# An expert layer with W1 as the stationary operand, its blocks copied to fixed buffers for each pair of tiles

## The chip, the core and the metric

One core of a Trainium2 chip runs the program. The metric is the device time of one execution in microseconds (us). The engines are TensorE (PE, with its weight loads apart as PEld), VectorE (DVE), ScalarE (ACT), GpSimd (POOL) and SyncE (SP). Sixteen DMA engines carry what SP's queue (hardware_dynamic) and POOL's queue (software_dynamic) ask for.

## What is computed

Cut to what matters, for x of 12500 rows and 256 columns:

```
z0 = layernorm(x);  G = zeros(256, 256) with G[src, dst] = edge_weight   (212500 edges; pairs above 255 fall away)
x  = x + z0 @ G
xn = layernorm(layernorm(x)) * gamma + beta
w  = softmax over the two largest of (xn @ Wr + br), of 8 experts
y  = sum over the 8 experts e of  w_e * ( gelu(xn @ W1[e] + b1[e]) @ W2[e] + b2[e] )      W1[e]: 256x512, W2[e]: 512x256
out = x + y
```

## The kernel before, in words

The front part (to about 440 us) reads the edge lists, finds the few edges that count, splits the weights, adds the edge product to x and routes: each row goes with its number, experts and weights into the slots of its two experts in DRAM (`slots`, rows of 260 numbers, lists filled up to pairs of 128-row tiles). The edge lists are the program's first loads (line 343): src and dst as 125 partitions of 1700 numbers each; DVE's first work waits for both (`raw_in`).

Every fp32 weight is kept as a high and a low half (`w1h`, `w1l`, `w2h`, `w2l`), and a product is three: high x high, high x low, low x high. So an operand made on the way (x, h) is also split: ACT copies the high half (`x_high`, `h_high`), DVE subtracts for the low one (`x_low`, `h_low`).

The expert stage goes over 105 pairs of tiles, 210 tiles; a pair belongs to one expert, whose number is read from a table (`experts`, line 76). For a tile, PE

- turns the loaded rows (`turn_z`, line 709: two 128x128 transposes),
- multiplies with x stationary and W1 moving (`up`, line 718: 6 products of 512 columns), giving rows of h,
- after DVE's b1 (`h_bias`) and ACT's Gelu turns h (`turn_h`, line 727: 4 transposes),
- and multiplies with h stationary and W2 moving (`down`, line 736: 12 products of 256 columns).

The order is written out by hand in each engine's `tile_step`: PE does turn_z of tile u+3, up of u+2, turn_h of u+1, down of u. Then DVE adds b2 (`y_bias`), ACT multiplies by the row's weight into `ysb` (`y_scale`, line 1309), and POOL scatters the tile's rows into `out` with an addition (`scatter_add`, line 556). Two pairs can hold the same output row, so the first scatter of a pair waits until both scatters of the pair before have landed (`y_out`):

```
if b == 0:
    for c in range(2):
        ... wait y_out[c], 32 * i + 16 * (u // 2)
```

`meta` (DVE, lines 1113 to 1116) takes row numbers and weights out of the loaded rows into small buffers (`yid`, `ywt`, four of each); it waits until the scatter that last used the buffer has landed. SP loads the next rows (`next_z`, line 451) when the buffer has been turned and `meta` has read it. b1, written to DRAM in the front part, comes back copied to all partitions (line 432, 2 MB), b2 likewise (line 450, 1 MB), both at the start of the expert stage.

## Time and profile before

| | us |
|---|---|
| median of 3 runs | 1201.21 (1200.22 to 1204.14) |
| the profiled execution | 1200.61 |
| its span | 1198.8 |
| PE busy | 1017.1 (85%) |
| DVE, ACT, POOL busy | 807.4, 621.6, 574.8 |

The span runs from the first to the last instruction of the profiled execution; 1.8 us of its time lie outside. Matmuls overlap in the records, so what PE can do is read from the distance between their starts and not from their durations. A scatter or a load has two times: that of the engine that issues it, and the landing, when its semaphore says that the data is there.

### The profile page before, as it was taken

What the parts mean: (1) busy time and instruction counts of PE and PEld (TensorE: products, weight loads), DVE (VectorE), ACT (ScalarE), POOL (GpSimd) and SP (SyncE); (2) the same over time, 40 slices, a digit from 0 to 9 for tenths busy, and PEclk for the clock granted to TensorE, in tenths of its full rate; (3) what the DMA queues carried; (4) which work ended last, traced back from release to release, by engine and by line L of the source; (5) the groups of instructions that cost most, each with busy time, mean ns of one, the idle gap of its engine ahead of it and who ended that gap; (6) DMA issues with size and microseconds to landing.
All of it is one profiled execution on the core that took longest, in us unless ns stands there. A gap on an engine that the chain in (4) does not pass through costs nothing.

```text
span 1198.8 us, 26635 instructions
## 1 busy us (share of the span) xinstructions
PE 1017.1 (85%) x6336; PEld 882.8 (74%) x6337; DVE 807.4 (67%) x2833; ACT 621.6 (52%) x1218; POOL 574.8 (48%) x489
## 2 busy tenths in 40 slices
PE   1483977877977409999999999999999999999994
PEld 0122766766756408999999999999999999999994
DVE  2895767757765525777777777677777777777673
ACT  1344645535545204556555555555565555555552
POOL 2554176566466742444444444444444444444443
PEclk9697878768777658999999999999999999999998
DMA  2345364554543472444444444444444444444443
GB/s 70 89 133 171 88 199 161 190 167 157 176 159 120 145 242 57 76 76 78 75 75 79 75 75 79 75 75 79 75 74 80 72 77 77 74 76 78 75 75 40
DMA packets 107007, 123.32 MB, mean 103 GB/s; under 512 B 12734, under 2 KB 98150, under 8 KB 106728
## 3 DMA queue, kind: packets, MB, share of 16 engines
q0 software_dynamic: 39904, 53.56, 25.6%
q1 hardware_dynamic: 67080, 69.52, 20.8%
q8 instruction: 7, 0.11, 0.0%
q14 instruction: 16, 0.13, 0.0%
HBM read 54.02 MB, written 69.00 MB: 103 GB/s over the span
## 4 chain that ended last, share of the span: by engine, by line
PE 70%; DVE 8%; POOL 7%; issue 6%; DMA 4%; ACT 2%; SPq 1%; DVEq 0%; ACTq 0%; POOLq 0%
PE psum L718 24%; PE psum L736 24%; PE psum L727 7%; POOL slots L538 7%; PE psum L642 4%; PE psum L709 4%; PE psum L630 3%; PE psum L654 2%; DMA slots<-arena_z,pos 1%; DMA arena_x<-in_dst_dram 1%; DMA out_dram<-arena_s,yid 1%; ACT arena_x L1215 1%; DVE bn L836 1%; ACT arena_z L1219 0%; DVE alive L897 0%
## 5 line engine op out<-in xcount | busy, mean ns | idle before, releaser
L556 POOL DMA_INDIRECT out_dram<-arena_s,yid x210 | 328.5, 1564 | 426.2 <-DMA out_dram<-arena_s,yid 311.8
L736 PE MATMUL psum<-w2h,hh 128*128 x840 | 252.8, 301 | 1.7 <-DVE hl L1128 1.7
L538 POOL DMA_INDIRECT slots<-arena_z,pos x196 | 190.1, 970 | 131.4 <-DVE pos L1009 72.3
L736 PE MATMUL psum<-w2h,hl 128*128 x840 | 235.7, 281 | 0.0
L736 PE MATMUL psum<-w2l,hh 128*128 x840 | 235.1, 280 | 0.0
L1128 DVE TENSOR_TENSOR hl<-psum,hh 128x512 fp32r<-128x512 f32 x210 | 145.2, 691 | 128.6 <-PE psum L736 127.8
L718 PE MATMUL psum<-w1h,xh 128*128 x420 | 185.8, 442 | 2.0 <-DVE xl L1122 2.0
L1134 DVE TENSOR_TENSOR arena_z<-psum,arena_x 128x512 f32<-128x512 f32 x210 | 144.8, 690 | 58.0 <-PE psum L718 56.8
L1309 ACT ACTIVATE arena_s<-arena_z,ywt 128x256 f32<-128x256 f32 x210 | 107.4, 511 | 117.5 <-DVE arena_z L1140 112.8
L1177 ACT ACTIVATE hh<-psum 128x512 fp32r<-128x512 f32 x210 | 125.7, 599 | 79.3 <-PE psum L727 79.3
L718 PE MATMUL psum<-w1l,xh 128*128 x420 | 166.5, 396 | 0.0
L718 PE MATMUL psum<-w1h,xl 128*128 x420 | 166.4, 396 | 0.0
L736 PEld LDWEIGHTS psum<-w2l,hh 128*128 128x128 f32 x840 | 160.5, 191 | 0.0
L736 PEld LDWEIGHTS psum<-w2h,hh 128*128 128x128 f32 x840 | 158.2, 188 | 2.3 <-issue 1.2
L736 PEld LDWEIGHTS psum<-w2h,hl 128*128 128x128 f32 x840 | 157.5, 188 | 0.0
L1177 ACT ACTIVATE xh<-psum 128x256 fp32r<-128x256 f32 x210 | 80.8, 385 | 135.9 <-PE psum L709 135.8
L1296 ACT ACTIVATE arena_z<-arena_z 128x512 f32<-128x512 f32 x210 | 131.5, 626 | 7.2 <-DVE arena_z L1134 7.2
L642 PE MATMUL psum<-table,arena_s 128*128 128x256 f32 x392 | 126.2, 476 | 0.1
L727 PE MATMUL psum<-ident,arena_z 128*128 128x128 f32 x840 | 126.1, 273 | 0.0
L727 PEld LDWEIGHTS psum<-ident,arena_z 128*128 128x128 f32 x840 | 105.0, 141 | 28.6
L1122 DVE TENSOR_TENSOR xl<-psum,xh 128x256 fp32r<-128x256 f32 x210 | 87.4, 416 | 46.9 <-ACT xh L1177 28.7
L709 PE MATMUL psum<-ident,arena_s 128*128 128x128 f32 x420 | 80.9, 275 | 29.8 <-DMA arena_s<-slots 29.8
(184 smaller groups left out, 1530.5 us busy)
## 6 DMA issues: line engine op xcount, KB each, us to landing
arena_s<-slots SPq DMA_DIRECT2D x210, 130.0 KB, 2.1
arena_x<-in_x_dram SPq DMA_DIRECT2D x14, 512.0 KB, 5.3
out_dram<-arena_s SPq DMA_DIRECT2D x14, 512.0 KB, 3.5
arena_z<-in_L_ffn_W_dram SPq DMA_DIRECT2D x24, 256.0 KB, 3.0
arena_x<-in_x_dram SPq DMA_DIRECT2D x13, 384.0 KB, 4.5
out_dram<-arena_s SPq DMA_DIRECT2D x13, 384.0 KB
out_dram<-arena_s,yid POOLq DMA_INDIRECT x210, 3.8
slots<-arena_z,pos POOLq DMA_INDIRECT x196
```

The lines of the kernel that those rows point to most:

```text
L538: pool.indirect_dma_start(slots[:, :], bass.IndirectOffsetOnAxis(ap=pos[b][0:n, k, s:s + 1], axis=0), zg[b][0:n, s, :], None).then_inc(sen ...
L556: pool.indirect_dma_start(out[:, :], bass.IndirectOffsetOnAxis(ap=yid[u][:, 0:1], axis=0), ysb[u][:, :], None, compute_op=ALU.add).then_in ...
L642: last = nc.tensor.matmul(bank[2 + q % 2][:, a * D:(a + 1) * D], xT[q % 2][:, a * D + k * P:a * D + (k + 1) * P], table[:, k, :], start=(k ...
L709: last = nc.tensor.transpose(bank[u % 2][:, k * P:(k + 1) * P], zin[u % ZB][:, k * P:(k + 1) * P], ident[:, :])
L718: last = nc.tensor.matmul(bank[2 + b], xs[b][:, k * P:(k + 1) * P], ws[:, bass.ds(e, 1), k, :].rearrange("p a h -> p (a h)"), start=(k == ...
L727: last = nc.tensor.transpose(bank[4 + b][:, k * P:(k + 1) * P], hact[b][:, k * P:(k + 1) * P], ident[:, :])
L736: last = nc.tensor.matmul(bank[6 + b][:, 0:D], hs[:, k * P:(k + 1) * P], ws[:, bass.ds(e, 1), k, :].rearrange("p a h -> p (a h)"), start=( ...
L1128: v.tensor_tensor(hl[:, :], bank[4 + b][:, :], hh[b][:, :].bitcast(F32), ALU.subtract).then_inc(hl_ready, 1)
L1134: v.tensor_tensor(hact[b], bank[2 + b], b1all[:, bass.ds(e, 1), :].rearrange("p a h -> p (a h)"), ALU.add).then_inc(h_added, 1)
L1177: return nc.scalar.activation(out_, in_, ACT.Copy)
L1296: nc.scalar.activation(hact[b], hact[b], ACT.Gelu).then_inc(h_ready, 1)
L1309: nc.scalar.activation(ysb[u % ZB][:, :], ysum[b], ACT.Copy, scale=ywt[u % ZB][:, :]).then_inc(y_ready[b], 1)
```

## The change

A pair of tiles is now one step. The expert's W1, high and low half together (8 KB a partition, 1 MB), is copied by an SP DMA from its place in the store `w1` into one of two fixed buffers `w1s` (`stage_w1`); W1's 128x128 blocks are the stationary operand, and the 256 rows of the pair move. The product comes out with the hidden units on the partitions, so `turn_h` is gone, b1 is a column per block and goes into the Gelu as its bias (`b1T`, loaded in columns in the front part), `h_bias` is gone, and h is split from the result in SBUF, in two halves `q`. The rows of a pair are loaded by one DMA, two neighbouring rows to a partition. ACT scales and POOL scatters twice a pair, as before. The edge lists are each loaded in two parts, 112 and 13 partitions. The buffers of the stage lie over those of the front part, which end before.

```diff
+EPARTS = ((0, 112), (112, EROWS))
...
-ZB = 4
+ZB = 2
+MB = 4
+UN = 4
+TAIL = UN + NPAIR % UN
...
-        w1h = sb("w1h", [P, E, KD, H], F32R)
-        w1l = sb("w1l", [P, E, KD, H], F32R)
+        w1 = sb("w1", [P, E, 2, KD, H], F32R)
+        w1h, w1l = w1[:, :, 0, :, :], w1[:, :, 1, :, :]
...
+        w1s = [sb(f"w1s{i}", [P, 2, KD, H], F32R) for i in range(2)]
+        b2all = sb("b2all", [P, E, D], F32)
+        zin = [sb(f"zin{i}", [P, 2, ROW], F32) for i in range(ZB)]
+        xh = [sb(f"xh{i}", [P, KD * PAIR], F32R) for i in range(2)]
+        xl = [sb(f"xl{i}", [P, KD * PAIR], F32R) for i in range(2)]
+        hact = [sb(f"hact{i}", [P, KH * PAIR], F32) for i in range(2)]
+        hh = [sb(f"hh{i}", [P, KH * PAIR], F32R) for i in range(2)]
+        hl = [sb(f"hl{i}", [P, KH * PAIR], F32R) for i in range(2)]
+        ysum = [sb(f"ysum{i}", [P, 2 * D], F32) for i in range(2)]
+        ysb = [sb(f"ysb{i}", [P, 2, D], F32) for i in range(2)]
...
-                sp.dma_start(raw[i].bitcast(a.dtype), a.rearrange("(p c) -> p c", p=EROWS)).then_inc(raw_in, 16)
+                rows = a.rearrange("(p c) -> p c", p=EROWS)
+                for lo, hi in EPARTS:
+                    sp.dma_start(raw[i].bitcast(a.dtype)[lo:hi, :], rows[lo:hi, :]).then_inc(raw_in, 16)
...
-            with sp.Fori(0, GROUPS // 2 - 2) as i:
+            for u in range(2):
+                turn_over(u, u)
+            sp.wait_ge(bias_out, 16)
+            with nc.allow_non_contiguous_dma(reason="a column for each expert and block"):
+                sp.dma_start(b1T[:, :], b1_dram.rearrange("e (k p) -> p (e k)", p=P)).then_inc(b1_in, 16)
+            with sp.Fori(1, GROUPS // 2 - 2) as i:
...
-            sp.wait_ge(bias_out, 16)
-            sp.dma_start(b1all, b1_dram.rearrange("(a e) h -> a e h", a=1).to_broadcast([P, E, H])).then_inc(b1_in, 16)
...
-                sp.dma_start(zin[u % ZB][:, :], slots[bass.ds(r + P * (u % 2), P), :]).then_inc(z_in[u % ZB], 16)
+                sp.dma_start(zin[u % ZB][:, :, :], slots[bass.ds(r, PAIR), :].rearrange("(p n) d -> p n d", n=2)).then_inc(z_in[u % ZB], 16)
...
+            def stage_w1(i, u):
+                j, b = UN * i + u, u % 2
+                e = sp.value_load(tile_i[0:1, 0, bass.ds(j, 1)], min_val=0, max_val=E - 1)
+                wait_from(sp, h_mm, 2 * (j - 1))
+                sp.dma_start(w1s[b][:, :, :, :].rearrange("p w k h -> p (w k h)").bitcast(F32),
+                             w1[:, bass.ds(e, 1), :, :, :].rearrange("p a w k h -> p (a w k h)").bitcast(F32)).then_inc(w_staged[b], 16)
+            def next_z(i, u):
+                r = pair_row(i, u)
+                sp.wait_ge(zx_mm, UN * i + u - ZB + 1)
+                sp.wait_ge(meta_ready, UN * i + u - ZB + 1)
                 load_z(r, u)
...
+            with sp.Fori(1, NPAIR // UN) as i:
+                for u in range(UN):
+                    next_z(i, u)
+                    stage_w1(i, u)
...
+                j = UN * i + u
+                for n in range(2):
+                    wait_apart(pool, y_ready, 2 * j + n + 1, pool_passed)
+                    if n == 0:
+                        for c in range(2):
+                            if isinstance(i, int):
+                                wait_from(pool, y_out[c], 16 * j)
+                            else:
+                                wait_apart(pool, y_out[c], 16 * j, pool_passed)
+                    pool.indirect_dma_start(out[:, :], bass.IndirectOffsetOnAxis(ap=yid[u % MB][:, n:n + 1], axis=0),
...
+            def up(i, u):
+                j, b = UN * i + u, u % 2
+                pe.wait_ge(w_staged[b], 32 * i + 16 * (u // 2) + 16)
                 pe.wait_ge(xl_ready, j + 1)
-                wait_from(pe, h_added, j - 1)
+                for q in range(2):
+                    wait_from(pe, h_ready, 2 * (j - 2) + q + 1 if isinstance(i, int) else 2 * j + q - 3)
+                    for m in range(2):
+                        hb = 2 * q + m
+                        for k in range(KD):
+                            for w, xs in ((0, xh), (1, xh), (0, xl)):
+                                last = nc.tensor.matmul(bank[2 + 2 * b + q][:, m * PAIR:(m + 1) * PAIR], w1s[b][:, w, k, hb * P:(hb + 1) * P],
+                                                        xs[b][:, k * PAIR:(k + 1) * PAIR], start=(k == 0 and w == 0 and xs is xh),
+                                                        stop=(k == KD - 1 and xs is xl))
+                    last.then_inc(h_mm, 1)
...
+                for n in range(2):
+                    for k in range(KH):
+                        if n == 0 and k % 2 == 0:
+                            pe.wait_ge(hl_ready, 2 * j + k // 2 + 1)
+                        for hs, ws in ((hh[b], w2h), (hh[b], w2l), (hl[b], w2h)):
+                            last = nc.tensor.matmul(bank[6 + b][:, n * D:(n + 1) * D], hs[:, k * PAIR + n * P:k * PAIR + (n + 1) * P],
+                                                    ws[:, bass.ds(e, 1), k, :].rearrange("p a h -> p (a h)"),
+                                                    start=(k == 0 and ws is w2h and hs is hh[b]), stop=(k == KH - 1 and hs is hl[b]))
...
+            def pair_step(i, u, es, left=UN):
                 if left > 2:
-                    up(i, u + 2, es[(u + 2) // 2])
+                    turn_pair(i, u + 2)
                 if left > 1:
-                    turn_h(i, u + 1)
-                down(i, u, es[u // 2])
+                    up(i, u + 1)
+                down(i, u, es[u])
...
+                j, b, r = UN * i + u, u % ZB, u % MB
                 z = zin[b]
-                dve.wait_ge(z_in[b], 16 * (i + u // ZB) + 16)
-                wait_from(dve, y_out[u % 2], 32 * i + 16 * (u // 2) - 16)
-                v.tensor_scalar(second[b][:, :], z[:, D + 1:D + 2], tile_e[:, bass.ds(2 * i + u // 2, 1)], None, ALU.not_equal).then_inc(meta_step, 1)
+                dve.wait_ge(z_in[b], 32 * i + 16 * (u // ZB) + 16)
+                for n in range(2):
+                    wait_from(dve, y_out[n], 16 * (j - 3))
+                wait_from(dve, meta_ready, j)
+                v.scalar_tensor_tensor(out=wadd[:, :], in0=z[:, :, D + 1], scalar=tile_e[:, bass.ds(j, 1)], in1=z[:, :, D + 3],
+                                       op0=ALU.not_equal, op1=ALU.mult).then_inc(meta_step, 1)
+                v.tensor_copy(yid[r][:, :], z[:, :, D])
                 dve.wait_ge(meta_step, j + 1)
-                v.tensor_copy(yid[b][:, :], z[:, D:D + 1])
...
+            def h_low(i, u, q):
+                j, b = UN * i + u, u % 2
+                half = slice(q * 2 * PAIR, (q + 1) * 2 * PAIR)
+                dve.wait_ge(hh_ready, 2 * j + q + 1)
+                v.tensor_tensor(hl[b][:, half], hact[b][:, half], hh[b][:, half].bitcast(F32), ALU.subtract).then_inc(hl_ready, 1)
...
                 if left > 2:
-                    h_bias(i, u + 2, es[(u + 2) // 2])
+                    x_low(i, u + 2)
                 if left > 1:
-                    meta(i, u + 1)
-                    h_low(i, u + 1)
-                y_bias(i, u, es[u // 2])
+                    h_low(i, u + 1, 0)
+                if left > 2:
+                    meta(i, u + 2)
...
+            def gelu(i, u, q, e):
+                j, b = UN * i + u, u % 2
+                act.wait_ge(h_mm, 2 * j + q + 1)
+                wait_from(act, hl_ready, 2 * (j - 2) + q + 1 if isinstance(i, int) else 2 * j + q - 3)
+                for m in range(2):
+                    hb = 2 * q + m
+                    ins = nc.scalar.activation(hact[b][:, hb * PAIR:(hb + 1) * PAIR], bank[2 + 2 * b + q][:, m * PAIR:(m + 1) * PAIR], ACT.Gelu,
+                                               bias=b1T[:, bass.ds(KH * e + hb, 1)])
+                ins.then_inc(h_ready, 1)
...
+                for n in range(2):
+                    wait_from(act, y_out[n], 16 * (j - 1))
+                    nc.scalar.activation(ysb[b][:, n, :], ysum[b][:, n * D:(n + 1) * D], ACT.Copy, scale=ywt[u % MB][:, n:n + 1]).then_inc(y_ready, 1)
+            def hidden(i, u, e):
+                for q in range(2):
+                    gelu(i, u, q, e)
+                    h_high(i, u, q)
...
+                    x_high(i, u + 2)
                 if not (isinstance(i, int) and i == 0 and u == 0):
                     y_scale(i, u - 1)
                 if left > 1:
-                    h_high(i, u + 1)
-                if left > 2:
-                    gelu(i, u + 2)
```

SP's queue in the steady loop, one round of the innermost steps. Before, two tiles of a pair (`slots` to the four `zin` in `arena_s`):

```order
L441 ISA [waits meta_ready,zx_mm]
L441 DMA arena_s<-slots 128x260
L438 ISA
L438 TENSOR_LOAD tile_i
L438 ISA x2
L455 REGISTER_ALU
L441 ISA [waits meta_ready,zx_mm]
L441 DMA arena_s<-slots 128x260
L441 ISA [waits meta_ready,zx_mm]
L441 DMA arena_s<-slots 128x260
```

With the change, the same place has one pair:

```order
L451 ISA
L451 TENSOR_LOAD tile_i
L451 ISA x2
L454 ISA [waits meta_ready,zx_mm]
L454 DMA zin<-slots 128x520
L465 ISA
L465 TENSOR_LOAD tile_i
L465 ISA x2
L58 REGISTER_ALU
L467 ISA [waits h_mm]
L467 DMA w1s<-w 128x2048
```

The row load still waits for `meta` and the turned buffer; behind it on the same engine now stands the copy of W1, which also waits for `h_mm`, the up step two pairs back.

DVE in the same loop, one tile before:

```order
L1121 REGISTER_ALU
L1122 TENSOR_TENSOR xl<-psum,xh 128x256 [waits xh_ready]
L1134 TENSOR_TENSOR arena_z<-psum,arena_x 128x512 [waits h_mm,hT_mm]
L1111 ISA
L56 REGISTER_ALU [waits z_in0]
L1113 ISA [waits y_out0]
L1113 TENSOR_SCALAR second<-arena_s,tile_e 128x1
L1115 CAST yid<-arena_s 128x1 [waits meta_step]
L1116 SCALAR_TENSOR_TENSOR ywt<-second,arena_s 128x1
L1128 TENSOR_TENSOR hl<-psum,hh 128x512 [waits y_mm,hh_ready]
L1140 TENSOR_TENSOR arena_z<-psum,arena_z 128x256 [waits y_mm,y_ready1]
```

With the change, one pair reads (`wadd`, `yid` and `ywt` are `meta`):

```order
L1148 REGISTER_ALU
L1149 TENSOR_TENSOR xl<-psum,xh 128x512 [waits xh_ready]
L1154 ISA
L1155 TENSOR_TENSOR hl<-hact,hh 128x512 [waits hh_ready]
L58 REGISTER_ALU [waits z_in1]
L1140 ISA [waits meta_ready,y_out1,y_out0]
L1140 SCALAR_TENSOR_TENSOR wadd<-zin,tile_e 128x2
L1142 CAST yid<-zin 128x2
L1144 TENSOR_TENSOR ywt<-wadd,zin 128x2 [waits meta_step]
L1154 REGISTER_ALU
L1155 TENSOR_TENSOR hl<-hact,hh 128x512 [waits hh_ready]
L58 REGISTER_ALU
L1161 ISA [waits y_mm,y_ready]
L1161 TENSOR_TENSOR ysum<-psum,b2all 128x512
```

`meta` was ahead of the subtraction for `hl` and is now between its two halves; its wait for `y_out` stands there too.

PE, one tile before:

```order
L709 MATMUL psum<-ident,arena_s 128x128 [waits xl_ready,z_in0]
L709 MATMUL psum<-ident,arena_s 128x128
L718 MATMUL psum<-w1h,xh 128x512 [waits h_added,xl_ready]
L718 MATMUL psum<-w1l,xh 128x512
L718 MATMUL psum<-w1h,xl 128x512
L718 MATMUL psum<-w1h,xh 128x512
L718 MATMUL psum<-w1l,xh 128x512
L718 MATMUL psum<-w1h,xl 128x512
L727 MATMUL psum<-ident,arena_z 128x128 [waits hl_ready,h_ready]
L727 MATMUL psum<-ident,arena_z 128x128 x3
L736 MATMUL psum<-w2h,hh 128x256 [waits y_added,hl_ready]
L736 MATMUL psum<-w2l,hh 128x256
```

With the change, the turns of a pair are followed by the start of the up step of the pair before it:

```order
L739 MATMUL psum<-ident,zin 128x128 [waits xl_ready,z_in0]
L739 MATMUL psum<-ident,zin 128x128 x3
L752 MATMUL psum<-xh,w1s 128x256 [waits h_ready,xl_ready,w_staged1]
L752 MATMUL psum<-xh,w1s 128x256
L752 MATMUL psum<-xl,w1s 128x256
L752 MATMUL psum<-xh,w1s 128x256 x2
L752 MATMUL psum<-xl,w1s 128x256
```

The hidden turns (line 727) are gone, and the up step has 24 products of 256 columns for a pair where it had 12 of 512.

## Rows read from the trace of the kernel before

**Rows 1.** The page: PE busy and clock in 40 slices; chain shares.

```profile
PE   1483977877977409999999999999999999999994
...
PEclk9697878768777658999999999999999999999998
...
PE 70%; DVE 8%; POOL 7%; issue 6%; DMA 4%; ACT 2%; SPq 1%; DVEq 0%; ACTq 0%; POOLq 0%
```

**Rows 2.** The timeline of POOL: start, duration, instruction [idle before <- releaser].

```profile
465.11 1.64 POOL L556 DMA_INDIRECT out_dram<-arena_s,yid  x1 [28.99 <-issue]
...
813.10 1.56 POOL L556 DMA_INDIRECT out_dram<-arena_s,yid  x1 [3.42 <-issue]
814.98 1.56 POOL L556 DMA_INDIRECT out_dram<-arena_s,yid  x1 [0.31 <-issue]
819.61 1.56 POOL L556 DMA_INDIRECT out_dram<-arena_s,yid  x1 [3.07 <-DMA out_dram<-arena_s,yid]
...
1187.36 1.56 POOL L556 DMA_INDIRECT out_dram<-arena_s,yid  x1 [2.91 <-DMA out_dram<-arena_s,yid]
```

**Rows 3.** The timeline of PE, 800 to 811 us, one tile.

```profile
802.39 0.39 PE L718 MATMUL psum<-w1l,xh 128*128 x1
802.62 0.39 PE L718 MATMUL psum<-w1h,xl 128*128 x1
...
803.55 0.60 PE L727 MATMUL psum<-ident,arena_z 128*128 128x128 f32 x4
803.90 0.36 PE L736 MATMUL psum<-w2h,hh 128*128 x1
804.10 0.28 PE L736 MATMUL psum<-w2l,hh 128*128 x1
804.22 0.28 PE L736 MATMUL psum<-w2h,hl 128*128 x1
...
805.40 0.38 PE L709 MATMUL psum<-ident,arena_s 128*128 128x128 f32 x2
```

**Rows 4.** Line 556, the scatter: its DMA's time to landing.

```profile
DMA to landing us min/median/max: 3.7/3.8/4.6
```

**Rows 5.** DMA queues and issues, 800 to 1000 us: packets, MB, share; count.

```profile
q0 software_dynamic: 8352, 7.61, 32.5%
q1 hardware_dynamic: 8209, 7.59, 15.1%
...
arena_s<-slots SPq DMA_DIRECT2D x58, 130.0 KB, 2.1
out_dram<-arena_s,yid POOLq DMA_INDIRECT x59, 3.8
```

**Rows 6.** Groups by line, 520 to 1180 us: busy, mean ns | idle before.

```profile
L1128 DVE TENSOR_TENSOR hl<-psum,hh 128x512 fp32r<-128x512 f32 x190 | 131.3, 691 | 115.8 <-PE psum L736 115.8
...
L1296 ACT ACTIVATE arena_z<-arena_z 128x512 f32<-128x512 f32 x191 | 119.6, 626 | 4.0 <-DVE arena_z L1134 4.0
L1177 ACT ACTIVATE hh<-psum 128x512 fp32r<-128x512 f32 x191 | 114.4, 599 | 72.9 <-PE psum L727 72.9
L1309 ACT ACTIVATE arena_s<-arena_z,ywt 128x256 f32<-128x256 f32 x190 | 97.2, 511 | 103.9 <-DVE arena_z L1140 100.4 <-DMA out_dram<-arena_s,yid 3.5
```

**Rows 7.** 440 to 446 us: busy of engines (instructions), PEclk, DMA share, GB/s.

```profile
440.00:446.00 6.00, 0.00 (x0) 0.00 (x0) 0.00 (x0) 0.00 (x0) 0.00 (x0) 0.50 0.90 341
```

**Rows 8.** The chain at the start, and 2 to 16 us by window.

```profile
1.25 15.31 DMA arena_x<-in_dst_dram
...
2.00:16.00 14.00, 0.00 (x0) 0.00 (x0) 0.00 (x0) 0.00 (x0) 6.48 (x33) 1.00 0.33 121
```

**Rows 9.** The timeline of SP's queue, in the front part.

```profile
2.03 0.88 SPq L346 DMA_DIRECT2D gam<-in_L_ffn_gamma_dram  x1
...
134.89 0.38 SPq L357 DMA_DIRECT2D arena_x<-in_x_dram  x1
145.68 0.39 SPq L366 DMA_DIRECT2D out_dram<-arena_s  x1
```

**Rows 10.** The chain at the start of the expert stage.

```profile
442.09 5.56 DMA arena_s<-slots
```

More of the change, by code:

```diff
@@ new lines, in build, with front @@
+        yid = [sb(f"yid{i}", [P, 2], U32) for i in range(MB)]
+        wadd = sb("wadd", [P, 2], F32)
+        b1T = sb("b1T", [P, E * KH], F32)
+        def front(name, shape, dt):
+            return front_ctx.enter_context(nc.sbuf_tensor(name, shape, dt))
+        front_ctx = ExitStack()
+        table = front("table", [P, KD, D], F32)
+        b1row = front("b1row", [E, H], F32)
+        XG = G * D
+        arena_x = front("arena_x", [P, 3 * XG], F32)
+        arena_z = front("arena_z", [P, 2 * G * ROW], F32)
@@ L330, in build @@
         y_added = sem("y_added")
-        y_ready = [sem(f"y_ready{i}") for i in range(2)]
+        y_ready = sem("y_ready")
         y_out = [sem(f"y_out{i}") for i in range(2)]
@@ L463, in _ @@
+            for u in range(NPAIR % UN):
+                next_z(NPAIR // UN, u)
+                stage_w1(NPAIR // UN, u)
         @block.gpsimd
@@ L750, in _ @@
             es = experts(nc, pe, tile_i[:, 0, :], 0)
-            for u in range(3):
-                turn_z(0, u)
-                if u < 2:
-                    up(0, u, es[0])
-            turn_h(0, 0)
-            for u in range(4):
-                tile_step(0, u, es)
-            with pe.Fori(1, NT // 4 - 1) as i:
+            turn_pair(0, 0)
+            turn_pair(0, 1)
+            up(0, 0)
+            for u in range(UN):
+                pair_step(0, u, es)
+            with pe.Fori(1, NPAIR // UN - 1) as i:
@@ L1124, in h_low @@
[L1124 to L1134 removed]
+                dve.wait_ge(xh_ready, UN * i + u + 1)
@@ L1301, in h_high @@
+            def h_high(i, u, q):
+                j, b = UN * i + u, u % 2
+                half = slice(q * 2 * PAIR, (q + 1) * 2 * PAIR)
+                act.wait_ge(h_ready, 2 * j + q + 1)
                 wait_from(act, y_mm, j - 1)
-                copy(hh[b][:, :], bank[4 + b][:, :]).then_inc(hh_ready, 1)
+                copy(hh[b][:, half], hact[b][:, half]).then_inc(hh_ready, 1)
             def y_scale(i, u):
-                j, b = 4 * i + u, u % 2
+                j, b = UN * i + u, u % 2
@@ L1314, in tile_step, with pair_step @@
+            def hidden(i, u, e):
+                for q in range(2):
+                    gelu(i, u, q, e)
+                    h_high(i, u, q)
+            def pair_step(i, u, es, left=UN):
+                if left > 2:
+                    x_high(i, u + 2)
                 if not (isinstance(i, int) and i == 0 and u == 0):
```

267 lines of the change are left out of this document (95 added, 172 removed).

## The prediction

> **What bounds the kernel now.** I read the page first: TensorE (PE) is full in every slice from 480 us to the end at the full clock, while before that it is half to three quarters busy; the chain that ended last lies on PE for 70% of the span [rows 1]. So the expert stage, 105 pairs of 128-row tiles, is PE's. Its length is taken from POOL's timeline: the first scatter of the first pair starts at 465.11 and that of the last at 1187.36 us [rows 2], so a pair takes 722.25 / 104 = **6.945 us**.
>
> PE's timeline shows what a pair is made of [rows 3]. A 128x512 product of the up step starts every 0.23 us (802.39 to 802.62), the four turns of the hidden tile take 0.35 us (803.55 to 803.90), a product with 256 moving columns starts every 0.12 us (804.10 to 804.22; eleven of them from 804.10 to 805.40, 0.118 each), and the first product after a turn costs 0.20 instead of 0.12.
>
> The second thing to see is how little slack POOL's chain has. The first scatter of a pair waits until both scatters of the pair before have landed. Where nothing else held it, the second one started 1.88 us after the first (813.10 to 814.98), and the next pair's first 4.63 us after that (to 819.61) [rows 2]. That chain alone needs **6.51 us** a pair, 0.43 less than PE takes now. A scatter lands 3.7 to 4.6 us after its issue, median 3.8 [rows 4]. In 200 us of this stage 59 scatters held the 16 DMA engines for 32.5%, 1.10 us each, and 58 row loads for 15.1%, 0.52 us each [rows 5].
>
> **The change part by part.**
>
> *PE.* A pair had 12 products of 512 columns (12 x 0.233 = 2.80), 24 of 256 (2.83), 8 hidden turns (0.70), 4 input turns and four dearer first products (the rest, 0.6). Afterwards it has 4 input turns (0.35, like the hidden four), 24 + 24 products of 256 columns (48 x 0.118 = 5.66) and one dearer first product (0.08): **6.1 us**. The hidden turns are gone, since the transposed hidden blocks come out of the product directly; products with W1 stationary cost the same columns as before. PE would give back 0.85 us a pair, were it still the bound.
>
> *ACT and DVE.* ACT has per pair one x copy and two h copies of 512 columns (3 x 0.60), four Gelus of 256 (at most the 0.63 of 512 columns each) and two scalings (2 x 0.51): at most 5.3 us. DVE has four operations of 512 columns (4 x 0.69) and three small ones, some 3.4 us [rows 6]. Neither bounds 6.1 us: 0.
>
> *The new transfer.* Each pair moves 128 rows of 8 KB, 1.05 MB, from the W1 store to a fixed buffer. No row shows a transfer within the chip's memory. The nearest rows are the loads of b1 and b2, with rows of 16 and 8 KB: in 440 to 446 us the engines were 0.90 busy and moved 341 GB/s, so 379 GB/s when full [rows 7], and 1.05 MB holds all 16 engines for **2.77 us**. Each row load of a pair is now one DMA, with two rows in a piece; I leave it at its old 1.04 us.
>
> Engine time a pair is then 2 x 1.10 + 1.04 + 2.77 = 6.0 us, under every period in question, so the engines aren't the bound by sum. What matters is when the transfer runs, and the order of the program fixes that. SP issues it straight behind the row load, and the row load waits for `meta`. `meta` of pair j waits until the scatters of pair j-4 have landed (four buffers of row numbers). PE runs some pairs ahead when POOL is the bound, so DVE stands at that wait, and one event, the landing of a pair's scatters, releases two things: POOL's next scatter, 0.8 us later (4.63 less the 3.8), and `meta` (three operations of 0.2), the row load and the W1 transfer, which SP issues some 1.5 us later. A scatter's descriptors take POOL 1.56 us to write [rows 2] before its rows move, so both reach the engines at about the same moment, in every pair.
>
> Bounds from there, counted from the first scatter's first packet. Alone, the second scatter's packets end at 1.88 + 1.10 = 2.98 us. If W1 goes wholly ahead, both scatters and W1 must pass: 2.77 + 2.20 = 4.97, that is 1.99 later and a pair of 8.50 us. If W1's rows only use what scatters leave, 0 and a pair of 6.51. If the queues share the engines evenly, the first scatter and as much of W1 are through at 2.20, the second scatter then shares with the 1.67 left of W1 and ends at 4.40: 1.42 later, **7.93 us**. Nothing excludes either end. The nearest row is the scatter beside a row load of 0.52 us: its landing moves from 3.7 up to 4.6 [rows 4], so what collides is added and not hidden. That speaks against the low end; I take the even share. 104 x (7.93 - 6.945) = **+102 us**.
>
> *Edge lists.* The first work of DVE waits for them: 15.31 us of the chain are this DMA, and from 2 to 16 us the engines are only 0.33 busy [rows 8]. Those 14 us at 0.33 are 4.6 us of all 16 engines. With four DMAs issued by 2.1 us, 4.6 us of moving and some 0.5 us for the rest of the landing, DVE starts near 7 instead of 16.5. Bounds: 0 (the division brings no more engines) and -10; I take **-9.5**. Behind it DVE has four operations of its own, and the other engines' first work waits for the last of them. The Trainium skill, *DMA: Bandwidth & Descriptors* (the paragraph "How many engines (k)"), says that a transfer runs on the largest number up to 16 that divides its partitions, hence 5 engines for 125 rows, 16 for 112 and 13 for 13; by it alone the term is the same.
>
> *b1.* The column form has 4096 pieces of 4 bytes. The nearest row: SP was 0.88 us at 256 such pieces, against 0.38 for a load of whole rows [rows 9], so up to 16 x 0.5 = 8 us of SP. It falls between the second group's last issue at 134.89 and the next at 145.68 [rows 9]: 10.8 us in which SP had nothing to issue. 0, with +5 as the upper end; its cover gone, it would hold the loads of group 4.
>
> *Start of the expert stage.* The 2 MB load of b1 leaves the queue ahead of the first row load, which took 5.56 us to land behind it [rows 10]; but the first up product now waits for two row loads, b2 and one W1 transfer in the same queue, about 1.4 + 2.8 + 2.8 us. I take **+1**, from -4 to +5.
>
> **Sum.** 1200.6 (the profiled execution; the median of the runs shown is 0.6 higher) + 102 - 9.5 + 0 + 1 = **1294 us**. What a measurement of this kernel can tell from no change is 0.3%, 3.6 us.
>
> **Rivals.**
> *W1 runs in the gaps (faster, 0.35).* Between the end of one pair's packets and the start of the next the engines carry no scatter for over 3 us, and a scatter packet may wait on its target while W1's rows pass. Then the POOL chain of 6.5 to 6.9 us is all that is left, 1146 to 1187. The place is the scatter's landing; the point from which it decides: against the 8.5 us that edges and start give, the pair may take 7.03 us, so W1 may cost POOL's chain 0.52 us of its 2.77. For it speak the idle half of the engines; against it, that both are released by the same landing.
> *PE stays the bound (0.04).* If the scatter chain could shorten to 6.1 us: 1200.6 - 8.5 - 88 = 1104. Against it: 6.51 is the shortest spacing seen.
> *W1 goes wholly ahead (slower still, 0.16).* 104 x 1.555 - 8.5: 1354. For it: W1 has eight long rows on each engine and its request comes as early as the scatter's. PE would idle a quarter of each pair; it had about such gaps in the first 400 us, at a granted clock of 0.7 to 0.9 [rows 1], which would add to this case.
> The Trainium skill, *DMA: Bandwidth & Descriptors* (Queues, rings and completion order, the paragraph on arbitration), says that an engine drains a whole packet of some 9 to 17 descriptors from one queue before it turns to the next; by this rule W1's eight rows would go as one, which is this rival and its 1354. No row here shows two queues with long rows at once.
> *Within 0.3% (0.04):* a pair of 7.0 to 7.06 us.
>
> **How the numbers follow.** The even share, with pairs from 7.1 to 8.3 us, has 0.41. Faster is 0.35 + 0.04 = 0.39 less 0.01 for a gap case that ends near even: 0.38; same 0.04; slower 0.41 + 0.16 and that 0.01: 0.58. The range runs from the low end of the gap case, 1150, into the case of W1 ahead, 1345: left out are the PE case, a little of the gap case and most of a slow clock. The likeliest case's own range is 1208 to 1333.
>
> **What would show it.** In the profile of the changed kernel: PE no longer full, waiting for `hl`, which waits for DVE, which waits in `meta` for the scatter's DMA; the scatter's landing up from 3.8 to about 5 us or more; POOL's wait for it as the longest entry of the chain; pairs of nearly 8 us. PE full in all slices with pairs of 6.1 us, or a landing still at 3.8, would make the prediction wrong; a first DVE operation still at 16 us would refute the term of the edge lists, and a gap at group 4 that of b1.

## The result, and the profile after

The changed kernel takes **1316.68 us** (median of 4 runs, 1310.01 to 1318.78), the kernel before 1201.70 beside it (4 runs, 1200.22 to 1204.14): a ratio of **1.0945 [1.090, 1.099]**, slower, as forecast (1294, range 1150 to 1345). The profiled execution took 1310.01 us, with a span of 1308.3.

The page of the changed kernel, the lines that answer to [rows 1]: PE and clock in 40 slices, and the chain by engine and by line.

```profile
PE   2675787776862698787888788787888888878772
...
PEclk9787888788775699999999999999999899999987
...
DMA 42%; DVE 16%; issue 13%; PE 11%; ACT 6%; POOL 6%; DVEq 2%; ACTq 1%; SPq 1%; POOLq 0%
DMA out_dram<-ysb,yid 39%; POOL slots L565 6%; DVE ysum L1161 5%; ACT ysb L1337 4%; PE psum L670 3%; PE psum L658 2%; DVE wadd L1140 2%; PE psum L752 1%; PE psum L682 1%; DMA slots<-arena_z,pos 1%; PE psum L765 1%; ACTq L1320 1%; ACT arena_x L1236 1%; DVE bn L861 1%; DMA w1s<-w 1%
```

PE was full from the first pair to the last; now it stands at 7 to 8 tenths, with the clock still nearly full. Of the chain it holds 11% instead of 70, and the largest piece is the scatters' DMA, 39%. The timeline of POOL, answering to [rows 2]: start, duration, instruction, idle before.

```profile
454.31 1.64 POOL L584 DMA_INDIRECT out_dram<-ysb,yid  x1 [30.17 <-ACT ysb L1337]
...
805.29 1.98 POOL L584 DMA_INDIRECT out_dram<-ysb,yid  x1 [4.30 <-DMA out_dram<-ysb,yid]
807.58 1.56 POOL L584 DMA_INDIRECT out_dram<-ysb,yid  x1 [0.30 <-ACT ysb L1337]
813.56 1.88 POOL L584 DMA_INDIRECT out_dram<-ysb,yid  x1 [4.42 <-DMA out_dram<-ysb,yid]
815.75 1.56 POOL L584 DMA_INDIRECT out_dram<-ysb,yid  x1 [0.30 <-ACT ysb L1337]
...
1296.89 1.56 POOL L584 DMA_INDIRECT out_dram<-ysb,yid  x1 [3.03 <-DMA out_dram<-ysb,yid]
```

A pair takes (1296.89 - 454.31) / 104 = **8.10 us**, where it took 6.945. It falls into two pieces, which the rest of this text uses: from the first scatter to the second 2.19 us (813.56 to 815.75; that is the median of all pairs), and from the second to the next pair's first 5.92 (median; 807.58 to 813.56 is one of 5.98). The second piece was 4.63 in the row that gave POOL's chain its floor [rows 2]. The scatter's landing has moved with it, from a median of 3.8 [rows 4] to 5.2:

```profile
DMA to landing us min/median/max: 3.6/5.2/7.4
```

Who waits for that landing is in the list of waits, 560 to 1280 us (us in total, times, longest):

```profile
POOL out_dram L584 <- DMA out_dram<-ysb,yid: 370.0, 85, 6.0
ACT ysb L1337 <- DVE ysum L1161: 325.4, 89, 5.6
DVE wadd L1140 <- DMA out_dram<-ysb,yid: 298.7, 89, 5.1
...
PE psum L765 <- DVE hl L1155: 125.7, 88, 3.4
```

One landing releases POOL and DVE (`wadd` is the first operation of `meta`); ACT and PE wait behind DVE. And it releases SP, whose timeline shows what starts then:

```profile
805.44 0.34 SPq L454 DMA_DIRECT2D zin<-slots  x1
806.66 0.50 SPq L467 DMA_DIRECT2D w1s<-w  x1
813.59 0.34 SPq L454 DMA_DIRECT2D zin<-slots  x1
814.80 0.51 SPq L467 DMA_DIRECT2D w1s<-w  x1
```

In a typical pair W1's copy is issued 1.2 to 1.4 us after the first scatter and 0.9 us before the second, whose landing ends the pair. The DMA issues of the page (KB each, median us to landing):

```profile
w1s<-w SPq DMA_DIRECT2D x105, 1024.0 KB, 5.3
zin<-slots SPq DMA_DIRECT2D x105, 260.0 KB, 2.7
```

In the first 12 us DVE's first operation answers to the 15.31 us in [rows 8], and in the chain PE alone, before POOL holds it, shows what a pair now costs PE: from 445.88 to 451.99, **6.11 us**.

```profile
10.10 1.93 DVE L801 TENSOR_TENSOR arena_s<-arena_x 125x1700 f32<-125x1700 int32 x1 [9.98 <-DMA arena_x<-in_dst_dram]
```

```profile
445.88 2.83 PE psum L752 x24
448.70 2.85 PE psum L765 x24
451.56 0.44 PE psum L739 x4
451.99 2.83 PE psum L752 x24
```

### The profile page after: what moved, and what is told of

Its sections match the earlier page's. It is cut to its first block, busy times and chain, and to the rows that moved or that the text cites. A ratio compares the mean times of both kernels' runs of the same rounds, so it can differ in the third digit from the quotient of the medians.

```text
span 1308.3 us, 25650 instructions
## 1 busy us (share of the span) xinstructions
PE 980.8 (75%) x6756; PEld 893.4 (68%) x6757; DVE 603.0 (46%) x2098; ACT 628.0 (48%) x1324; POOL 608.4 (47%) x489
## 4 chain that ended last, share of the span: by engine, by line
DMA 42%; DVE 16%; issue 13%; PE 11%; ACT 6%; POOL 6%; DVEq 2%; ACTq 1%; SPq 1%; POOLq 0%
DMA out_dram<-ysb,yid 39%; POOL slots L565 6%; DVE ysum L1161 5%; ACT ysb L1337 4%; PE psum L670 3%; PE psum L658 2%; DVE wadd L1140 2%; PE psum L752 1%; PE psum L682 1%; DMA slots<-arena_z,pos 1%; PE psum L765 1%; ACTq L1320 1%; ACT arena_x L1236 1%; DVE bn L861 1%; DMA w1s<-w 1%
## 5 line engine op out<-in xcount | busy, mean ns | idle before, releaser
L584 POOL DMA_INDIRECT out_dram<-ysb,yid x210 | 361.6, 1722 | 514.6 <-DMA out_dram<-ysb,yid 426.6
L752 PE MATMUL psum<-xh,w1s 128*128 128x256 f32 x1680 | 316.5, 289 | 3.8 <-DMA w1s<-w 3.8
L1337 ACT ACTIVATE ysb<-ysum,ywt 128x256 f32<-128x256 f32 x210 | 95.6, 502 | 368.8 <-DVE ysum L1161 363.9
L752 PEld LDWEIGHTS psum<-xh,w1s 128*128 128x128 f32 x1680 | 262.6, 193 | 4.2 <-DMA w1s<-w 4.2
L752 PE MATMUL psum<-xl,w1s 128*128 128x256 f32 x840 | 236.9, 282 | 0.0
L1155 DVE TENSOR_TENSOR hl<-hact,hh 128x512 fp32r<-128x512 f32 x210 | 145.3, 692 | 195.0 <-ACT hh L1198 195.0
L1320 ACT ACTIVATE hact<-psum,b1T 128x256 f32<-128x256 f32 x420 | 172.1, 459 | 7.9 <-PE psum L752 7.5
L752 PEld LDWEIGHTS psum<-xl,w1s 128*128 128x128 f32 x840 | 160.2, 191 | 0.0
L1198 ACT ACTIVATE hh<-hact 128x512 fp32r<-128x512 f32 x210 | 132.6, 632 | 6.7
L670 PEld LDWEIGHTS psum<-table,arena_s 128*128 128x128 f32 x392 | 88.1, 237 | 14.1 <-issue 0.4
```

Source lines behind the costliest of these rows:

```text
L584: pool.indirect_dma_start(out[:, :], bass.IndirectOffsetOnAxis(ap=yid[u % MB][:, n:n + 1], axis=0), ysb[u % 2][:, n, :], None, compute_op= ...
L670: last = nc.tensor.matmul(bank[2 + q % 2][:, a * D:(a + 1) * D], xT[q % 2][:, a * D + k * P:a * D + (k + 1) * P], table[:, k, :], start=(k ...
L752: last = nc.tensor.matmul(bank[2 + 2 * b + q][:, m * PAIR:(m + 1) * PAIR], w1s[b][:, w, k, hb * P:(hb + 1) * P], xs[b][:, k * PAIR:(k + 1) ...
L1155: v.tensor_tensor(hl[b][:, half], hact[b][:, half], hh[b][:, half].bitcast(F32), ALU.subtract).then_inc(hl_ready, 1)
L1198: return nc.scalar.activation(out_, in_, ACT.Copy)
L1320: ins = nc.scalar.activation(hact[b][:, hb * PAIR:(hb + 1) * PAIR], bank[2 + 2 * b + q][:, m * PAIR:(m + 1) * PAIR], ACT.Gelu, bias=b1T[:, ...
```

## The experiments

Three theories stood. **A**: the landing that releases the scatters releases the copy too, and the two meet in the DMA engines. **B**: the new chain of waits through `meta`, DVE and SP is long by itself, whatever is moved. **C**: 1 MB a pair costs the engines its time wherever it lies. The runs in one table; "first" and "last" are the starts of the first scatter of the first and of the last pair on POOL's timeline, pair = (last - first) / 104, the two pieces are medians over the pairs, landing is the median of the scatter's line.

| kernel | us | first | last | pair | 1st to 2nd | 2nd to next 1st | landing |
|---|---|---|---|---|---|---|---|
| the change | 1316.68 | 454.31 | 1296.89 | 8.10 | 2.19 | 5.92 | 5.2 |
| e1_eighth | 1179.2 | 462.53 | 1165.92 | 6.76 | 2.19 | 4.54 | 3.9 |
| e2_half | 1201.48 | 465.13 | 1188.18 | 6.95 | 2.19 | 4.73 | 4.1 |
| e3_late | 1195.83 | 463.19 | 1180.74 | 6.90 | 2.19 | 4.63 | 4.3 |
| e5_cond | 1212.72 | 468.10 | 1201.51 | 7.05 | 2.19 | 4.57 | 4.0 |
| e6_order | 1184.61 | 465.61 | 1175.26 | 6.82 | 1.87 | 4.62 | 3.9 |
| e7_wfirst | 1736.24 | 473.99 | 1723.01 | 12.01 | 1.87 | 10.26 | 3.9 |
| e8_rows | 1329.39 | 460.81 | 1316.24 | 8.23 | 2.19 | 6.08 | 4.9 |
| e9_order | 1302.15 | 462.44 | 1287.85 | 7.94 | 1.87 | 6.12 | 5.4 |
| e10_late_order | 1202.09 | 465.50 | 1192.67 | 6.99 | 1.87 | 5.09 | 4.6 |
| e11_best | **1156.28** | 462.11 | 1143.30 | 6.55 | 1.87 | 4.61 | 3.9 |

**Fewer bytes.** From the third pair on, e1_eighth copies 1 KB of each partition's 8, and e2_half 4 KB; the rest of a buffer keeps the blocks of an earlier expert.

```
-sp.dma_start(w1s[b][:, :, :, :]..., w1[:, bass.ds(e, 1), :, :, :]...)
+sp.dma_start(w1s[b][:, 0, 0, 0:256], w1[:, bass.ds(e, 1), 0, 0, 0:256]...)   e1_eighth
+sp.dma_start(w1s[b][:, 0, :, :]..., w1[:, bass.ds(e, 1), 0, :, :]...)        e2_half
```

> The W1 copy of each pair from the third on moves only 1 KB a partition instead of 8 KB (an eighth of the bytes; most of each product then uses the W1 of an earlier pair); every wait and every DMA is still there. Theory A (the copy's rows and the scatter's rows share the DMA engines because one landing releases both): the scatter's landing goes back from 5.2 us to 3.8-4.2, a pair from 8.1 to 6.5-6.9 us, the kernel to about 1160-1190 us. Theory B (the longer pair comes from the new chain of waits: meta for the scatter, behind it the row load and the copy on SP, and one step for two tiles, whatever the copy moves): pairs stay within 0.3 us of 8.1 and the kernel above 1280 us. Theory C (the 1 MB holds the engines so long in all that nothing else fits, so time goes with bytes): about 8.1 less 7/8 of 2.8 us, that is PE's 6.1 us, 1115 us.

> Only the high half of W1 is copied from the third pair on, 4 KB a partition (the low halves stay those of an earlier pair). Theory A: the half copy, some 1.3 us of all engines, fits for the larger part between the packets of the pair's two scatters (0.8-1.0 us apart) and in front of them, so more than half of the loss is gone: pairs of 6.8-7.3 us, 1185-1235 us. Theory B: no change, 8.1 us. Theory C: linear in the bytes, half of the way back to 6.1, 7.1 us, near A and not told from it by this run alone, but told by it together with the eighth.

Measured: 1179.2 and 1201.48 us (one run each). With an eighth of the bytes the second piece falls from 5.92 to 4.54 us; every wait of the change is still there, so B falls. Half the bytes give back nearly all, 4.73: the cost isn't in proportion to the bytes, which speaks against C. And 6.76 us is more than the 6.51 that the row of before let POOL's chain come down to [rows 2]: the first scatter's issue takes 1.88 us, not 1.56, as in the changed kernel above. Timeline of POOL, e2_half:

```profile
799.69 1.88 POOL L587 DMA_INDIRECT out_dram<-ysb,yid  x1 [3.19 <-DMA out_dram<-ysb,yid]
801.88 1.56 POOL L587 DMA_INDIRECT out_dram<-ysb,yid  x1 [0.30 <-ACT ysb L1340]
806.65 1.88 POOL L587 DMA_INDIRECT out_dram<-ysb,yid  x1 [3.21 <-DMA out_dram<-ysb,yid]
```

**The same bytes at another moment.** e3_late: SP waits for one landing more ahead of the copy.

```
+wait_apart(sp, y_out[0], 16 * (j - 4), sp_passed)
 wait_from(sp, h_mm, 2 * (j - 1))
 sp.dma_start(w1s[b]..., w1[:, bass.ds(e, 1), ...])
```

> The whole 1 MB is copied for every pair, but SP issues it after the first scatter of the pair five back has landed, so that it moves between one pair's scatters and the next pair's. The same bytes, one wait more. Theory A: the collision is gone, landing back to about 4 us, pairs of 6.6-7.1 us, 1165-1220 us. Theory B: one wait more in the chain, pairs of 8.1 us or longer. Theory C: same bytes, same 8.1 us, 1315 us.

Measured: 1195.83 us (10 runs), 0.996 [0.9945, 0.9975] of before. All the megabytes are moved, 229 GB/s on average from 500 to 1100 us against 193 in the change, and the pair is 6.90: C falls and A stands. Timelines of POOL and of SP, e3_late:

```profile
799.72 1.56 POOL L591 DMA_INDIRECT out_dram<-ysb,yid  x1 [0.30 <-ACT ysb L1344]
804.33 1.89 POOL L591 DMA_INDIRECT out_dram<-ysb,yid  x1 [3.05 <-DMA out_dram<-ysb,yid]
806.52 1.56 POOL L591 DMA_INDIRECT out_dram<-ysb,yid  x1 [0.30 <-ACT ysb L1344]
```

```profile
802.67 0.51 SPq L474 DMA_DIRECT2D w1s<-w  x1
804.38 0.34 SPq L456 DMA_DIRECT2D zin<-slots  x1
```

The copy now starts 2.95 us behind a second scatter and 1.66 ahead of the next first one. What it still meets is the first scatter, which has the 2.2 us until the second is issued in hand.

**The edge lists alone.** e4_edges is the kernel before with these lists in two parts.

```
-sp.dma_start(raw[i]..., a.rearrange("(p c) -> p c", p=EROWS))
+for lo, hi in ((0, 112), (112, EROWS)):
+    sp.dma_start(raw[i]...[lo:hi, :], rows[lo:hi, :])
```

> The kernel before with the edge lists in two parts alone. Expected from the trace of the changed kernel, where DVE's first operation starts at 10.1 us instead of 16.6: 6.4 us less, 1195 us (ratio 0.9946), if all that follows hangs on it; my prediction's term was 9.5 us less. A rival: a later wait (the weights' loads or the edge weights) swallows it, 0 to 3 us.

Measured: 1197.08 us (7 runs), 0.9954 [0.9933, 0.9975]: 5.5 us less by the ratio (3 to 8). DVE's first operation starts at 10.20 us.

**Copying only where the expert changes**, and **DVE's order**. e5_cond branches on SP; e6_order is e5_cond with `meta` moved.

```
+old = sp.value_load(tile_i[0:1, 0, bass.ds(j - 2, 1)], ...)
+with sp.If(e > old):
     sp.dma_start(w1s[b]..., w1[:, bass.ds(e, 1), ...]).then_inc(w_staged[b], 16)
+with sp.If(e <= old):
+    sp.dma_start(w1s[b][0:16, 0, 0, 0:1], ...).then_inc(w_staged[b], 16)
```

```
 h_low(i, u + 1, 0)
-meta(i, u + 2)
 h_low(i, u + 1, 1)
 y_bias(i, u, es[u])
+meta(i, u + 2)
```

> The change, but SP copies a pair's W1 only where its expert differs from that of the pair two before (whose blocks lie in the same fixed buffer); otherwise it moves 16 floats instead, to count the semaphore up. Nothing is left out of the computation. With 8 experts in rising order some 14 of the 103 later pairs keep the 1 MB copy. Theory A (a copy beside the scatters lengthens the landing on which the pair turns): 14 pairs near 8.1 us and the rest near the 6.76 us of the run with an eighth of the bytes, so a mean near 6.9 and 1185 to 1200 us. Theory B (the new waits, SP's queue or the new order of POOL and DVE make the pair long, whatever is moved): the same pairs of 8.1 us, over 1300 us. If the branch in SP's queue costs z its time (two branches and one more table load a pair), PE waits for zin and the pair is 7 us or more with short landings.

> The kernel with the copy made only where the expert changes, and beside it another order on DVE: meta of the pair after next comes last in a pair's step, behind the second subtraction for hl and the bias sum, not between the two subtractions. With meta in the middle, DVE is released by the same landing as POOL, and its hl subtraction (0.69 us, two operands in SBUF) runs just as POOL issues the first scatter, which takes 1.67 to 1.88 us there where the second takes 1.56. If that overlap is what lengthens the issue, the first issue takes 1.56, the second follows 1.88 us after it rather than 2.19, and the pair is 0.3 us shorter than in the run beside it: some 30 us less, near 1160. If the issue has its length from something else, both are the same within 0.5%. If the rest of the pair (ACT's ysb, which comes after the bias sum) was released too late by meta's place, up to 0.3 us more may be won, down to PE's 6.1 us pair, which is the floor of both.

Measured: e5_cond 1212.72 us (4 runs), 1.0085 [1.006, 1.0109]; e6_order 1184.61 (4 runs), 0.9839 [0.9803, 0.9874]. In e5_cond both kinds of pair stand side by side. Its timelines of POOL and of SP:

```profile
802.32 1.98 POOL L595 DMA_INDIRECT out_dram<-ysb,yid  x1 [5.00 <-DMA out_dram<-ysb,yid]
804.60 1.56 POOL L595 DMA_INDIRECT out_dram<-ysb,yid  x1 [0.30 <-ACT ysb L1348]
811.20 1.88 POOL L595 DMA_INDIRECT out_dram<-ysb,yid  x1 [5.03 <-DMA out_dram<-ysb,yid]
813.38 1.56 POOL L595 DMA_INDIRECT out_dram<-ysb,yid  x1 [0.30 <-ACT ysb L1348]
817.91 1.88 POOL L595 DMA_INDIRECT out_dram<-ysb,yid  x1 [2.96 <-DMA out_dram<-ysb,yid]
```

```profile
804.51 0.55 SPq L475 DMA_DIRECT2D w1s<-w  x1
811.22 0.34 SPq L455 DMA_DIRECT2D zin<-slots  x1
813.41 0.60 SPq L478 DMA_DIRECT2D w1s<-w  x1
```

Line 475 is the 1 MB copy, line 478 the 16 floats. The second scatter at 804.60, with the copy beside it, turns the pair after 6.60 us; the one at 813.38 without it after 4.53. So a pair without a copy is 6.77 us (the median of all pairs, of which only 14 have one), as in e1_eighth, and the 14 with one are 8.6 to 9.1. My number for those was 8.1: the table load and the branches put the copy 2.0 to 2.2 us behind the first scatter instead of 1.2 to 1.4, right beside the second, and it costs 2.0 us there instead of 1.4. Over 14 pairs that is some 10 us, most of what the mean pair (7.05) lies above the expected 6.9; the moment counts, as A says.

In e6_order both issues take 1.56 us and the second piece stays (4.57 and 4.62), so the pairs without a copy lose 0.28 us (6.77 to 6.49), and the kernel 28 us. The gain is the 30 us expected; the level, 1160, was missed with that of e5_cond. Timeline of POOL, e6_order:

```profile
818.64 1.56 POOL L595 DMA_INDIRECT out_dram<-ysb,yid  x1 [2.95 <-ACT ysb L1348]
820.51 1.56 POOL L595 DMA_INDIRECT out_dram<-ysb,yid  x1 [0.30 <-issue]
```

**Two that gave nothing** (one run each). e7_wfirst exchanges two calls on SP, e8_rows splits the copy into rows of 2 KB.

```
-next_z(i, u)
 stage_w1(i, u)
+next_z(i, u)
```

```
-sp.dma_start(w1s[b][:, :, :, :]..., w1[:, bass.ds(e, 1), :, :, :]...)
+for k in range(KD):
+    sp.dma_start(w1s[b][:, :, k, :], w1[:, bass.ds(e, 1), :, k, :]...)
```

> The change, but SP issues a pair's W1 copy ahead of its z load instead of behind it: same bytes, some 1.6 us earlier against the scatters, so beside the pair's first scatter rather than its second. Theory A: what sets the pair is the landing of the second scatter; the first lands long before it. The copy, with some 5.3 us from issue to landing, then ends some 2 to 3 us after the second is issued and not 4 or more; the second's landing is nearer 4.4 than 5.2, and the pair 6.9 to 7.6 us: 1185 to 1260 us. Theory C (the bytes cost the engines the same wherever they lie in the pair): 8.1 us and 1310. If z, now behind 8 KB rows on the same queue, comes too late, PE waits for zin and the pair may be over 8.1.

> The change, but W1 is copied by two transfers of rows of 2 KB (one for each block of 128 features) instead of one of rows of 8 KB: same bytes, same moment, four times the packets, one more issue of SP's (0.5 us). If a scatter's 1 KB rows wait behind whole 8 KB rows (0.324 us each on a DMA engine) at every turn between the queues, the second scatter's landing falls from 5.2 towards 4.0 us and the pair from 8.10 towards 7 us: 1200 to 1260 us. If the engines share by bytes or the copy's whole time has to pass, the pair stays within 0.2 of 8.1; if shorter rows are slower to copy, it is over 8.3 us, 1335 us or more.

Measured: e7_wfirst 1736.24 us, far outside what A had said; the warning at the end of its expectation came true, and by more. The chain of waits, e7_wfirst:

```profile
803.69 0.51 SPq L467 DMA_DIRECT2D w1s<-w  x1
...
805.26 4.49 DMA zin<-slots
809.79 1.12 PE psum L739 x4
810.91 4.83 PE psum L752 x24
815.75 0.05 SPq L467
815.85 0.50 SPq L467
```

The copy waits for PE's up step (`h_mm`), z now stands behind that wait in SP's queue, PE's next turns need z, and the next up step comes after the turns: a closed loop of issue, landing, turns and up step, 12 us, in which nothing overlaps. I had seen z's place behind the bytes, not behind the wait. The up step takes 4.83 us in it instead of 2.83, its products 0.21 us apart, but for the last ones, and not 0.12: PE had stood idle for 3.36 us ahead of 809.79, and from 809 to 815 us the granted clock is 0.50, the lower of the two levels, 1.2 of 2.4 GHz. From 800 to 1100 us its mean is 0.78. Whether the earlier moment would have been better for the scatters this run can't tell.

e8_rows took 1329.39 us, with a pair of 8.23: rows a quarter as long don't shorten it. How the rows pass the engines is in the packets of the change, for the pair that starts at 813.56, from 816 to 819 us and from 819.5 to 821 (packets, MB, share of the 16 engines):

```profile
q1 hardware_dynamic: 112, 0.92, 75.6%
q0 software_dynamic: 119, 0.12, 30.2%
...
q0 software_dynamic: 135, 0.12, 54.8%
```

Here a scatter row does pass in turn with an 8 KB row, 119 to 112; the first scatter and the copy take all that time, and 114 of the pair's 256 scatter rows, nearly all of the second scatter, come only when the copy's rows are through (the other 21 of the 135 packets are of a few bytes). In e8_rows the order is another: from 812 to 813.5 us, say, 310 packets of the copy's queue pass and no scatter row. The pair is no shorter, so the turn between rows isn't what it hangs on. What the landing follows is the end of the copy: the second scatter lands some 0.7 us behind it wherever the copy was issued 1.2 to 2.2 us behind the first scatter (medians, 560 to 1100 us: 0.71 in the change, 0.79 in e2_half, 0.69 in e9_order below and in e6_order's pairs with a copy).

**The order on the change itself, and all together.** e9_order is the change with DVE's order altered, e10_late_order is e3_late with it, e11_best has the branch, the order, and e3_late's wait inside the branch that copies. Nothing is left out of its computation.

> The change with nothing but DVE's order altered: meta of the pair after next last in a pair's step. The whole 1 MB copy of every pair and its moment stay. If the hl subtraction under the issue of the first scatter is the term of 0.31 us that the prediction did not have (issue 1.88 instead of 1.56), it falls away here as it did where the copies were few: the second scatter 1.87 us after the first, the landing as in the change (5.2 us), the pair 8.10 - 0.28 = 7.8 us, 1280 to 1290 us. If the collision takes it back (the second scatter, 0.3 us earlier, lies no better against the copy and lands 0.3 us later), the pair stays at 8.1 and the time at 1310 to 1317.

> Every pair's 1 MB copy, issued only when the first scatter of the pair five before has landed, and DVE's order altered as in the run beside it. Theory A: with the copy out of the second scatter's way and the issue short, POOL's chain is 1.87 + 4.6 us, the pair 6.5 to 6.6 us, 0.3 less than with the late copy alone (6.85), and the time near 1165 to 1172. If z, which is late behind the copy on SP's queue (PE waited 43.5 us for zin with the late copy alone), or PE's 6.1 us sets the pair, it stays near 6.8 and the time at 1190 to 1196.

> All three together: a pair's W1 copied only where its expert differs from that of the pair two before, those copies late (when the first scatter of the pair five before has landed), and DVE's order altered. Against the same without the late copy (1184.6 us; pairs of 6.49 without a copy and some 8.6 with one, 16 of them): the 16 come down to 6.5 to 7 us, some 27 us less, near 1157. If the late wait in SP's branch holds back z instead, the 16 pairs stay over 7.5 and the time over 1172.

Measured: e9_order 1302.15 us (4 runs), 1.0827 [1.0804, 1.0851]. The second scatter follows after 1.87 us, but the second piece grows from 5.92 to 6.12: of 0.32 us half is taken back. The copy's issue stays 1.2 us behind the first scatter, so the second now starts only 0.6 us behind the copy's issue, not 0.9, and lands 0.69 us behind the copy, as in the change. Both expectations were too simple; the truth lies between them.

e10_late_order: 1202.09 us (10 runs), 0.9992 [0.9974, 1.0009], so no gain on e3_late's 0.996, rather a loss of some 4 us by the ratios. The second piece is 5.09 instead of 4.63. Timelines of ACT and of POOL, e10_late_order:

```profile
796.02 0.90 ACT L1344 ACTIVATE ysb<-ysum,ywt 128x256 f32<-128x256 f32 x2
```

```profile
804.21 1.56 POOL L591 DMA_INDIRECT out_dram<-ysb,yid  x1 [3.51 <-ACT ysb L1344]
```

The row names ACT, but the `ysb` of this scatter had been ready since 796.92. What ended the wait is the second scatter's landing, as in the change: it came at 803.42, and in all pairs from 560 to 1100 us POOL starts 0.79 us behind it (1.66 at most). That landing takes 4.29 us here and 3.83 in e3_late (medians), so the time that the shorter issue gave is lost again in the landing, as in e9_order, and a little more. z, 1.5 us behind the late copy, lands 4.4 us after its issue and so moves beside both scatters; whether its rows or the copy's last ones hold them, no run separates. PE waits for z in both kernels (48.1 us in all here, 41.0 in e3_late), and neither that nor PE sets the pair, so neither side of the expectation came true.

e11_best: **1156.28 us** (4 runs), 0.9606 [0.9564, 0.9647], faster than both kernels. Its pair is 6.55 us, behind the first six pairs none is over 7.4, those with a copy included, and PE is full again. Page of e11_best:

```profile
PE   2484978867968605999999999999999999999991
```

Its floor is POOL's own chain, 1.87 + 4.61 us, still above PE's 6.11.

## Why the prediction was right

The sign, the mechanism and the range were right. Against the profiled executions the sum reads: forecast 1200.6 + 102 - 9.5 + 0 + 1 = 1294, measured 1310.01 - 1200.61 = 109.4, of which 104 x (8.10 - 6.945) = 120 are pairs and 454.31 - 465.11 = -10.8 lie ahead of the first scatter.

- *PE 6.1 us a pair*: 6.11. PE gave back 0.83 us a pair and nobody could use it.
- *ACT and DVE bound nothing by their sums*: right, 628.0 and 603.0 us busy in the whole span. But DVE's order cost something, below.
- *One landing releases POOL's scatter and, through `meta` and z, W1's copy*: right, in the rows above and by e1_eighth and e3_late.
- *The even share, 1.42 us of collision, between 0 and 1.99*: the second piece is 5.92 in the change and 4.54 in e1_eighth, so **1.38**. The size fits, but the working behind it supposed that scatter and copy share the engines evenly. They do reach them at about the same time, but pass row for row, where a row of the copy holds an engine for 0.32 us and one of a scatter for 0.10, and the second scatter comes through last of all. By the even share half the bytes would cost some 0.6 us and cost 0.19, and the same copy 0.8 us later (e5_cond) costs 2.0, the upper end. So the price depends on when the copy is through, and the agreement is in part luck. The rule of whole packets in the Trainium skill, *DMA: Bandwidth & Descriptors* (Queues, rings and completion order), had given 1.99 for this kernel; the change's 1.38 and its rows in turn are against it, and e5_cond's 2.0 is near it.
- *POOL's floor of 1.88 + 4.63 us*: this is the term that was mis-sized. The 1.88 was the shortest spacing of two scatters in before; the change has 2.19 in every typical pair, 0.31 more, and 104 x 0.31 = 32 us. The prediction had costed DVE's new order at nothing; e6_order and e9_order, which alter it, have 1.87. (Nor was 6.51 the shortest pair of before, as the prediction says in a rival: one took 6.34.) The rest (4.54 for 4.63, 1.38 for 1.42) makes 13 us the other way; together they are the 18 us by which the pairs came out longer.
- *Edge lists -9.5*: DVE starts 6.5 us earlier (16.58 to 10.10), not 9.5; alone they gave 5.5 us. The transfer takes 7.96 us in the chain, more than the 4.6 of pure moving and 0.5 that I had allowed.
- *b1 at nothing*: right; SP took 0.66 us for its issue, at 129.87.
- *Start of the expert stage +1*: from the first z issue to the first scatter 25.5 us (428.85 to 454.31) instead of 23.0 (442.09 to 465.11), +2.4; the first up product waits 8.01 us for W1's first copy. In the profiled execution z is issued 13.2 us earlier than before. The edge lists explain at most 6.5 of them, and not surely that: in e4_edges' profiled execution DVE starts 6.4 us earlier and z is issued only 0.7 earlier, at 441.40. The rest arises in the front part, in which the two kernels differ otherwise only in the load of b1; nine more kernels with these lists and this way of loading b1 and z start their first scatter from 460.81 to 468.10. The median of the change lies 6.7 above its profiled run. Both may be one variation of the front part from run to run, but only profiled runs show it, so this stays open.

Of the rivals, *W1 in the gaps* didn't happen by itself, but e3_late made it happen: with the copy beside work that has slack, 6.85 to 6.9 us, inside the 6.5 to 6.9 given for it. *W1 wholly ahead* (8.50) is near what e5_cond's 14 pairs show (8.6 to 9.1). *PE the bound* never came near: no trace has a mean pair under 6.55.

## What to carry to other kernels

When a transfer is added, ask which event releases it and what else that event releases: 1 MB a pair cost 1.38 us where it met the scatter on which the pair turns, and some 0.1 us where it met one with slack (e3_late; with the shorter issue, e10_late_order against e11_best, 0.44). Before moving it, follow the whole wait that it brings into its queue (e7_wfirst), and before hiding a copy, ask whether it is needed: 89 of 105 moved what was already there. A chain's floor from one row of before holds only as long as the work beside that row stays the same.
